# Head terms laid out in SBUF and moved straight into the operand stacks, in a six-layer transformer block on eight cores

## Chip, cores and metric

One Trainium2 chip, all 8 NeuronCores. The metric is the device time of one launch in microseconds (us), that of the slowest core; lower is better.

## What is computed

Four sequences of 512 tokens, width 512, pass through six residual sublayers: expert FFN, attention, expert FFN, second FFN, second attention, second FFN. The two attentions (32 heads of 16) are what the change touches:

```python
# first attention: one K and one V head shared by all 32 query heads
scores = jnp.einsum('bqhd,bkd->bhqk', q, k) * scale
scores = jnp.where(causal[None, None], scores + bias[None], -jnp.inf)
attn = jax.nn.softmax(scores, axis=-1)
out = jnp.einsum('bhqk,bkd->bqhd', attn, v).reshape(b, s, h)
...
# second attention: K and V for every head, ALiBi slopes by key position
scores = jnp.einsum('bqhd,bkhd->bhqk', q, k) * scale
scores = scores + alibi[None, :, None, :]
scores = jnp.where(causal[None, None, :, :], scores, jnp.float32(-1000000000.0))
```

`x` is (4, 512, 512) f32, `Wq` (512, 512), `Wkv` (512, 32), `w_qkv` (1536, 512).

## The kernel before, in words

Two cores share a sequence. Both compute the first attention for all 512 queries; in the second, each core has 256 queries and all 512 keys. Engines run hand-written instruction streams that meet at semaphores; DMAs are issued from SyncE's queue (SP) and some from GpSimd (POOL).

**Six terms.** Scores must be near f32 in bf16 products. Each q and k is split in three bf16 parts, high, mid and low: ScalarE copies the high part out of PSUM (`high`, L767 to L787), VectorE takes the rest (L988, L990), ScalarE copies mid from it (L787), VectorE subtracts for low (`low`, L974 to L993). Six products of parts are wanted, so the operand of a head has 6 x 16 rows of terms, then 6 rows that add the slope times the key position, then 3 rows that subtract the row's maximum: 105 rows. Such operands of four heads (one unit) make a stack: `Qs` and, in the second attention, `Ks`. The first attention's keys are one operand, `k_all`. There are 8 units and 6 stacks.

**Chunks.** Projections come in chunks of 8 heads (two units), 128 rows in the order (dimension, head): five items in the first attention (`HEAD0`: Q0, K, Q1, Q2, Q3), eight in the second (`HEAD1`: K0, Q0, ... K3, Q3). The parts of an item lie in `q_parts` or `k_parts`, double-buffered over chunks.

**Layout by way of DRAM.** `store_parts` (L365) sends a chunk's parts to the DRAM tensors `spread_q` and `spread_k` in three DMAs that repeat the parts into six terms; `load_stack` (L1247) waits until they have landed and loads a unit's stack, 105 rows, in one DMA. Slope rows were put into `spread_q` and `spread_k` ahead of it (L1338 to L1345). SP issues the stores of Q, GpSimd those of the second attention's K (L1238). From chunk 2 on, `high` waits until the store of two chunks earlier has landed (L777).

**A unit.** `max_scores` (L524) makes scores from the first 102 rows, VectorE reduces them to negated maxima (`maxima`, L995) and splits these in three (`split_max`), TensorE turns them (`max_rows`), ScalarE copies them out (`nm_rows`, `copy_max`, L789), SP moves them into the stack's last rows (`load_max`, L1257), and only then `scores` (L553) runs on all 105 rows, followed by the exponentials and the products with V. Maxima of units n+1 and n+2 are made beside unit n. VectorE's order at the start: the items' `low` up to `at.first` (Q2 in the first attention, K3 in the second), then maxima and split of unit 0, then the last item Q3. ScalarE's: all items, then nm_rows of unit 0.

**SP's order.** After the start's loads: the items of `HEAD0` (L1348: stores, and stack loads two at a time), then `units` (L1289): load_max of units 0 and 1, and in each unit n the load of stack n + 6, the packing of outputs (`pack`) and, at even n from 2, storing and loading the inverted sums. The queue is in order, so a wait holds all that follows.

Beside the first attention GpSimd splits the weights of later layers in high and low (`split_half`), with 512 KB loads and stores.

## Time and profile before

| what | us |
| --- | --- |
| median of 3 runs | 399.17 |
| lowest and highest run | 393.46, 403.8 |
| the profiled execution | 394.61 |
| its span on the slowest core, core 5 | 392.4 |
| spans of the eight cores | 381.1 to 392.4 |

| engine | busy us | share of the span |
| --- | --- | --- |
| TensorE | 295.2 | 75% |
| VectorE | 217.1 | 55% |
| ScalarE | 117.6 | 30% |
| GpSimd | 68.5 | 17% |

Durations come from the profiled execution; the 2.2 us between its time and its span lie around the first and last instruction. PE is TensorE, PEld its weight loads, DVE VectorE, ACT ScalarE, SPq SyncE's queue. L12 is line 12 of the program. Idle time of an engine that holds nobody costs nothing.

### The profile page before, as it was taken

How to read it: one execution, taken by the hardware profiler on the slowest of the kernel's cores; microseconds unless marked ns; L12 is line 12 of the kernel's file. 1: busy time of each engine (PE TensorE's matmuls, PEld its weight loads, DVE VectorE, ACT ScalarE, POOL GpSimd, SP SyncE). 2: the span in 40 equal slices, each digit the busy share in tenths (PEclk: the TensorE clock that was granted, in tenths of full speed). 3: DMA queues.
4: the chain of work that ended last, by engine and by line, in shares of the span. 5: the costliest groups of instructions: out<-in, count | busy, mean ns of one | idle time of the engine just before them, and what ended most of it. 6: DMA issues, size and time to landing. Idle time of an engine off the chain costs nothing.

```text
span 392.4 us, 5204 instructions; the slowest of 8 cores (381.1 to 392.4 us)
## 1 busy us (share of the span) xinstructions
PE 295.2 (75%) x1912; PEld 175.8 (45%) x1912; DVE 217.1 (55%) x629; ACT 117.6 (30%) x201; POOL 68.5 (17%) x72
## 2 busy tenths in 40 slices
PE   0777854507998899899599999993504988879596
PEld 0636842102333333245357777881202544445274
DVE  5679334804677878316988257054501578641842
ACT  5332231203665455730112103142101434441000
POOL 4000961545455600000200000044000000000000
PEclk9988995656999999999999979996855899987759
DMA  5961077793745210100500011067674262200001
GB/s 139 284 179 22 0 245 213 213 267 105 251 127 182 81 38 12 44 2 0 213 1 3 0 27 28 0 190 199 150 212 126 76 184 82 78 23 2 0 0 53
DMA packets 24336, 39.75 MB, mean 101 GB/s; under 512 B 5618, under 2 KB 14091, under 8 KB 24056
## 3 DMA queue, kind: packets, MB, share of 16 engines
q1 hardware_dynamic: 20760, 26.84, 24.2%
q0 software_dynamic: 3552, 12.58, 9.7%
q8 instruction: 15, 0.25, 0.3%
q14 instruction: 9, 0.07, 0.1%
HBM read 24.04 MB, written 13.39 MB: 95 GB/s over the span
## 4 chain that ended last, share of the span: by engine, by line
PE 42%; DVE 23%; DMA 21%; SPq 6%; issue 3%; ACT 3%; POOL 0%; ACTq 0%; DVEq 0%
DMA spread_q<-q_parts 11%; PE Y L388 11%; DVE neg_max L1004 7%; PE S L388 6%; PE Y L589 5%; DMA Qs<-nm_rows 4%; PE Y L538 3%; PE S L575 3%; SPq L374 2%; PE S L406 2%; PE S L567 2%; PE Y L461 2%; PE Y L414 2%; DMA w_b<-in_b_base 2%; PE Y L540 2%
## 5 line engine op out<-in xcount | busy, mean ns | idle before, releaser
L1004 DVE TENSOR_REDUCE neg_max<-Y 128x1 f32<-128x512 f32 (+3 forms) x136 | 81.4, 652 | 59.8 <-PE Y L540 59.5
L803 ACT ACTIVATE probs<-S 128x1024 f32<-128x1024 f32 (+1 forms) x80 | 62.0, 806 | 48.6 <-PE S L569 25.9
L589 PE MATMUL Y<-probs,vv 128*32 128x128 f32 (+5 forms) x512 | 40.1, 388 | 1.4 <-ACT probs L803 0.9
L575 PE MATMUL S<-Qs,k_all 105*128 105x512 bf16 x80 | 29.2, 398 | 14.4 <-DMA Qs<-nm_rows 13.5
L538 PE MATMUL Y<-k_all,Qs 102*128 102x128 bf16 (+3 forms) x128 | 31.2, 330 | 10.7 <-DMA Qs<-spread_q 10.0
L567 PE MATMUL S<-Qs,Ks 105*128 105x256 bf16 (+3 forms) x128 | 16.7, 257 | 16.2 <-DMA Qs<-nm_rows 16.2
L538 PE MATMUL Y<-Ks,Qs 102*128 102x256 bf16 (+1 forms) x64 | 19.5, 355 | 11.8 <-DMA Ks<-spread_k 6.8
L414 PE MATMUL Y<-ident,xhat 128*128 128x128 f32 x88 | 13.8, 304 | 17.2 <-DVE xhat L895 17.2
L575 PEld LDWEIGHTS S<-Qs,k_all 105*128 105x128 bf16 x80 | 8.0, 100 | 37.6 <-issue 21.2
L540 PE MATMUL Y<-causal,identb 128*128 128x128 bf16 (+2 forms) x88 | 23.3, 264 | 0.0
L538 PEld LDWEIGHTS Y<-k_all,Qs 102*128 102x128 bf16 x128 | 11.8, 103 | 25.2 <-issue 13.7
L374 POOL DMA_DIRECT2D spread_k<-k_parts x12 | 8.2, 683 | 74.7 <-DVE k_parts L993 74.7
L414 PEld LDWEIGHTS Y<-ident,xhat 128*128 128x128 f32 x88 | 11.0, 155 | 20.1 <-DVE xhat L895 10.0
L567 PEld LDWEIGHTS S<-Qs,Ks 105*128 105x128 bf16 x128 | 8.8, 106 | 23.2 <-issue 20.0
L904 DVE TENSOR_TENSOR act_low<-Y,act_high 128x512 fp32r<-128x512 f32 x14 | 9.1, 684 | 17.8 <-ACT act_high L738 17.8
L589 PEld LDWEIGHTS Y<-probs,vv 128*32 128x32 f32 x512 | 10.3, 109 | 18.3 <-ACT probs L803 9.4
L818 ACT COPY o_raw<-Y 128x512 f32<-128x512 f32 (+1 forms) x16 | 7.7, 479 | 31.2 <-PE Y L589 31.2
L738 ACT CAST act_high<-Y 128x512 fp32r<-128x512 f32 x14 | 7.6, 591 | 28.8 <-PE Y L414 28.7
L540 PE MATMUL Y<-causal_own,identb 128*128 128x256 bf16 (+1 forms) x48 | 16.0, 334 | 0.0
L1058 DVE RECIPROCAL den<-S 128x128 f32<-128x128 f32 x6 | 5.7, 952 | 18.1 <-PE S L598 18.1
L538 PEld LDWEIGHTS Y<-Ks,Qs 102*128 102x128 bf16 x64 | 6.4, 103 | 18.9 <-issue 8.9
L881 DVE BATCH_NORM_STATS2 ln_stats<-x 128x6 f32<-128x512 f32 x20 | 12.8, 680 | 2.9 <-DMA x<-in_x 2.9
(222 smaller groups left out, 631.3 us busy)
## 6 DMA issues: line engine op xcount, KB each, us to landing
Qs<-spread_q SPq DMA_DIRECT2D x8, 420.0 KB, 5.9
Ks<-spread_k SPq DMA_DIRECT2D x8, 420.0 KB, 6.6
Qs<-spread_q SPq DMA_DIRECT2D x8, 210.0 KB, 4.8
spread_q<-q_parts SPq DMA_DIRECT2D x4, 384.0 KB, 6.5
spread_k<-k_parts POOLq DMA_DIRECT2D x4, 384.0 KB, 6.2
x<-in_x SPq DMA_DIRECT2D x4, 256.0 KB, 5.1
staged<-in_w_q POOLq DMA_DIRECT2D x2, 512.0 KB, 8.8
w_q<-in_wq SPq DMA_DIRECT2D x1, 1024.0 KB, 9.9
```

The lines of the kernel that those rows point to most:

```text
L374: eng.dma_start(spread[c, row * HD:(row + count) * HD].rearrange("(i d) h t -> (d h) i t", d=HD), src).then_inc(out_sem, 16)
L388: last = pe.matmul(dst, a, b, start=start and i == 0, stop=stop and i == len(factors) - 1)
L414: last = pe.transpose(Y[t][:, k * P:(k + 1) * P], xhat[:, t, k * P:(k + 1) * P], ident[:])
L538: pe.matmul(view[:, i, :], queries(at, n)[0:MAX0, j, tile_of(qt)], keys(at, n, j, MAX0, slice(0, wide)), start=i == 0, stop=False)
L540: pe.matmul(view[:, :, wide - masked:wide], identb[:], mask[:].unsqueeze(1).broadcast_to([P, len(heads), masked]), start=False, stop=True) ...
L567: pe.matmul(bank[:, b, :], keys(at, n, j, USED, tile_of(kt)), queries(at, n)[:, j, kt * at.width:at.queries], start=b == 0, stop=False)
L575: last = pe.matmul(bank, keys(at, n, 0, USED, tile_of(kt)), queries(at, n)[:, :, tile_of(qt)], start=True, stop=qt != kt)
L589: last = pe.matmul(pO[32 * j:32 * (j + 1), kt * at.width:at.queries], v, probs_for(at, kt, j), start=kt == 0, stop=kt == QT - 1)
L803: act.activation(probs_of(at, kt, members), scores_view(at, i), ACT.Exp, scale=SCORE_SCALE).then_inc(s["exp_done"], 1)
L881: return dve.bn_stats(stats[:, t, :], x_of(tag)[:, t, :])
L904: dve.tensor_tensor(act_low[:, :, tile_of(t)], Y[t][:].rearrange("p (k q) -> p k q", k=KC), act_high[:, :, tile_of(t)].bitcast(F32), ALU.s ...
L1004: dve.tensor_reduce(neg_max[:, qt, heads[0]:heads[0] + m], turning[at.at[item] % 3][:, 0:m * wide].rearrange("p (h k) -> p h k", h=m), AX. ...
```

## The change

The parts' buffers get six slots an item in place of three, and ScalarE fills all six: after the high copy one more copy repeats it into two slots (of Q: 0, 3, 5; of K: 0, 1, 2), after the mid copy one repeats it into one slot. A counter `again_done` tells of the repeats. `load_heads` then moves a head's 16 partitions (every eighth) with their six slots into 96 rows of a stack, inside SBUF, four DMAs a unit. `store_parts`, `spread_q` and `spread_k` are gone. Slope terms go through one small DRAM tensor, from which each Q stack gets 6 rows; the second attention's key rows of all stacks are written once, between the attentions. There are five stacks in place of six, so inside unit n the load is that of stack n + 5. SP loads Q, GpSimd the second attention's K. The high copy of a chunk from 2 on waits until both stacks of two chunks earlier are loaded. `k_all` gets its own place, and the first attention's keys go there in one DMA.

```diff
-STACKS = 6
+STACKS = 5
 PARTS = 3
-SLOPE0 = 6 * HD
-MAX0 = SLOPE0 + 6
+TERMS = 6
+SLOPE0 = TERMS * HD
+MAX0 = SLOPE0 + TERMS
...
-        (q_parts0,), (q_parts1, k_parts1) = shared([("q_parts0", [P, 2 * PARTS, SEQ], BF16)],
-                                                   [("q_parts1", [P, 2 * PARTS, OWN_SEQ], BF16), ("k_parts1", [P, 2 * PARTS, SEQ], BF16)])
+        (q_parts0,), (q_parts1, k_parts1) = shared([("q_parts0", [P, 2 * TERMS, SEQ], BF16)],
+                                                   [("q_parts1", [P, 2 * TERMS, OWN_SEQ], BF16), ("k_parts1", [P, 2 * TERMS, SEQ], BF16)])
...
-        (k_all, v_first, vv0, k_parts0, slope_rows), (vv1,) = shared(
-            [("k_all", [USED, SEQ], BF16), ("v_first", [KV_COLS, SEQ], F32), ("vv0", [P, QT, HD, 2], F32),
-             ("k_parts0", [3 * HD, 2, SEQ], BF16), ("slope_rows", [HEADS, USED - SLOPE0, SEQ], BF16)],
+        k_all = sb("k_all", [USED, SEQ], BF16)
+        (key_rows, v_first, vv0, k_parts0, slope_rows), (vv1,) = shared(
+            [("key_rows", [4, SEQ], F32), ("v_first", [KV_COLS, SEQ], F32), ("vv0", [P, QT, HD, 2], F32),
+             ("k_parts0", [HD, TERMS, SEQ], BF16), ("slope_rows", [HEADS, TERMS, SEQ], BF16)],
...
-        spread_q = {"m_": dram("spread_q0", (CHUNKS, USED, CH, SEQ), BF16),
-                    "h_": dram("spread_q1", (CHUNKS, USED, CH, OWN_SEQ), BF16)}
-        spread_k = dram("spread_k", (CHUNKS, USED, CH, SEQ), BF16)
+        slope_dram = dram("slope_terms", (TERMS, HEADS, SEQ), BF16)
...
+        Q_TERMS, K_TERMS = ((0, 3, 5), (1, 4), (2,)), ((0, 1, 2), (3, 4), (5,))
+
+        def term(at, kind, c, i):
+            buffer, wide = slice(TERMS * (c % 2), TERMS * (c % 2 + 1)), at.queries if kind == "Q" else SEQ
+            if not at.own_k:
+                slots = q_parts0[:, buffer] if kind == "Q" else k_parts0
+            else:
+                slots = (q_parts1 if kind == "Q" else k_parts1)[:, buffer]
+            return slots[:, i, 0:wide]
...
-            loads = 2 if at.own_k else 1
-            eng.wait_ge(AT[at.tag]["loaded"][n % STACKS], (n // STACKS + 1) * loads * 16)
-
-        def store_parts(eng, at, i, kind, c):
-
+            eng.wait_ge(AT[at.tag]["loaded"][n % STACKS], (n // STACKS + 1) * (UH + 1) * 16)
+            if at.own_k:
+                eng.wait_ge(AT[at.tag]["keys_loaded"][n % STACKS], (n // STACKS + 1) * UH * 16)
+
+        def terms_done(eng, at, i):
             eng.wait_ge(AT[at.tag]["lo_done"], i + 1)
-            parts = chunk_parts(at, kind, c)
-            for row, first, count in ((0, 0, 3), (3, 1, 2), (5, 2, 1)):
-                if kind == "Q":
-                    src, spread, out_sem = parts[:, 0:count, :], spread_q[at.tag], AT[at.tag]["spread_out"][c % 2]
-                else:
-                    src, spread, out_sem = parts[:, first:first + 1, :].broadcast_to([P, count, SEQ]), spread_k, AT[at.tag]["keys_out"][c % 2]
-                eng.dma_start(spread[c, row * HD:(row + count) * HD].rearrange("(i d) h t -> (d h) i t", d=HD), src).then_inc(out_sem, 16)
+            eng.wait_ge(AT[at.tag]["again_done"], 2 * (i + 1))
+
+        def stack_free(eng, at, n):
+            if n >= STACKS:
+                eng.wait_ge(AT[at.tag]["s_ready"], (n - STACKS + 1) * len(at.pieces))
+
+        def load_heads(eng, at, n, kind, stack, out_sem):
+            for j in range(UH):
+                h, buffer = (n % 2) * UH + j, TERMS * (n // 2 % 2)
+                parts = q_parts0 if not at.own_k else q_parts1 if kind == "Q" else k_parts1
+                eng.dma_start(stack[0:SLOPE0, n % STACKS, j, :], parts[h::CH, buffer:buffer + TERMS, :]).then_inc(out_sem, 16)
...
-                pe.wait_ge(s["kv_in"], 2 * 16)
+                pe.wait_ge(s["kv_in"], 16)
...
+                            pe.wait_ge(keys1_in, 16)
...
+                    if c >= 2:
+                        for n in (2 * c - 4, 2 * c - 3):
+                            if kind == "Q":
+                                act.wait_ge(s["loaded"][n], (UH + 1) * 16)
+                            else:
+                                act.wait_ge(s["keys_loaded"][n], UH * 16)
+                    src = head_bank(at, i)[rows, 0:wide]
+                    if at.own_k:
+                        col = c + (CHUNKS if kind == "K" else 0)
+                        act.activation(term(at, kind, c, slots[0][0]), src, ACT.Identity, bias=b_qk1[:, col:col + 1]).then_inc(s["hi_done"], 1)
+                    else:
+                        act.copy(term(at, kind, c, slots[0][0]), src).then_inc(s["hi_done"], 1)
+                    act.wait_ge(s["hi_done"], i + 1)
+                    act.copy(terms(at, kind, c, slots[0][1:]), term(at, kind, c, slots[0][0]).unsqueeze(1).broadcast_to([rows.stop, 2, wide])
+                             ).then_inc(s["again_done"], 1)
                     if not at.own_k and kind == "K":
-                        act.copy(k_all[0:3 * HD, :], head_bank(at, i)[0:3 * HD, :]).then_inc(s["hi_done"], 1)
                         act.copy(v_first[V0:KV_COLS, :], head_bank(at, i)[V0:KV_COLS, :]).then_inc(s["v_in"], 1)
-                        mid, left = k_parts0[:, 0, :], rest[0:3 * HD, :]
-                    else:
-                        if c >= 2:
-                            act.wait_ge(s["spread_out" if kind == "Q" else "keys_out"][c % 2], PARTS * 16)
-                        wide = at.queries if kind == "Q" else SEQ
-                        src = head_bank(at, i)[:, 0:wide]
-                        if at.own_k:
-                            col = c + (CHUNKS if kind == "K" else 0)
-                            act.activation(part(at, kind, c, 0), src, ACT.Identity, bias=b_qk1[:, col:col + 1]).then_inc(s["hi_done"], 1)
-                        else:
-                            act.copy(part(at, kind, c, 0), src).then_inc(s["hi_done"], 1)
-                        mid, left = part(at, kind, c, 1), rest[:, 0:wide]
                     act.wait_ge(s["rest_done"], i + 1)
-                    act.copy(mid, left).then_inc(s["mid_done"], 1)
+                    act.copy(term(at, kind, c, slots[1][0]), rest[rows, 0:wide]).then_inc(s["mid_done"], 1)
+                    act.copy(term(at, kind, c, slots[1][1]), rest[rows, 0:wide]).then_inc(s["again_done"], 1)
...
+                        dve.wait_ge(s["again_done"], 2 * i)
...
-                for i, (kind, c) in enumerate(HEAD1):
-                    if kind == "K":
-                        store_parts(pool, ATT1, i, kind, c)
+                for n in range(UNITS):
+                    terms_done(pool, ATT1, HEAD1.index(("K", n // 2)))
+                    if n == 0:
+                        pool.wait_ge(AT["m_"]["out_done"], QT)
+                    stack_free(pool, ATT1, n)
+                    load_heads(pool, ATT1, n, "K", Ks1, AT["h_"]["keys_loaded"][n % STACKS])
...
-                    s, c, heads = AT[at.tag], n // 2, slice((n % 2) * UH, (n % 2 + 1) * UH)
-                    if n >= STACKS:
-                        sp.wait_ge(s["s_ready"], (n - STACKS + 1) * len(at.pieces))
-                    sp.wait_ge(s["spread_out"][c % 2], PARTS * (c // 2 + 1) * 16)
-                    sp.dma_start(queries(at, n), spread_q[at.tag][c, :, heads, :]).then_inc(s["loaded"][n % STACKS], 16)
-                    if at.own_k:
-                        sp.wait_ge(s["keys_out"][c % 2], PARTS * (c // 2 + 1) * 16)
-                        sp.dma_start(Ks1[:, n % STACKS], spread_k[c, :, heads, :]).then_inc(s["loaded"][n % STACKS], 16)
+                    s, stack = AT[at.tag], Qs1 if at.own_k else Qs0
+                    stack_free(sp, at, n)
+                    terms_done(sp, at, head_items(at).index(("Q", n // 2)))
+                    load_heads(sp, at, n, "Q", stack, s["loaded"][n % STACKS])
+                    sp.dma_start(stack[SLOPE0:MAX0, n % STACKS], slope_dram[:, n * UH:(n + 1) * UH, 0:at.queries]).then_inc(s["loaded"][n % STACKS], 16)
...
-                for c in range(CHUNKS):
-                    for tag in spread_q:
-                        sp.dma_start(spread_q[tag][c, SLOPE0:USED].rearrange("k h t -> h k t"),
-                                     slope_rows[c * CH:(c + 1) * CH, :, 0:spread_q[tag].shape[3]]).then_inc(got_rows, 16)
-                sp.wait_ge(keys_in, 3 * 16)
-                for c in range(CHUNKS):
-                    sp.dma_start(spread_k[c, SLOPE0:USED], k_all[SLOPE0:USED, :].unsqueeze(1).broadcast_to([USED - SLOPE0, CH, SEQ])
-                                 ).then_inc(keys1_in, 16)
+                sp.dma_start(slope_dram.rearrange("k h t -> h k t"), slope_rows[:]).then_inc(got_rows, 16)
                 s = AT["m_"]
-                sp.wait_ge(got_rows, 2 * CHUNKS * 16)
-                for i, (kind, c) in enumerate(HEAD0):
-                    if kind == "K":
-                        sp.wait_ge(s["mid_done"], i + 1)
-                        sp.dma_start(k_all[3 * HD:5 * HD, :], k_parts0[0:2 * HD, 0, :]).then_inc(s["kv_in"], 16)
-                        sp.wait_ge(s["lo_done"], i + 1)
-                        sp.dma_start(k_all[5 * HD:6 * HD, :], k_parts0[0:HD, 1, :]).then_inc(s["kv_in"], 16)
-                        load_stack(ATT0, 0)
-                        load_stack(ATT0, 1)
-                    else:
-                        store_parts(sp, ATT0, i, kind, c)
-                        if 0 < c and 2 * c < STACKS:
-                            load_stack(ATT0, 2 * c)
-                            load_stack(ATT0, 2 * c + 1)
+                sp.wait_ge(got_rows, 16)
+                load_stack(ATT0, 0)
+                terms_done(sp, ATT0, HEAD0.index(("K", 0)))
+                sp.dma_start(k_all[0:SLOPE0, :], k_parts0[:]).then_inc(s["kv_in"], 16)
+                for n in range(1, STACKS):
+                    load_stack(ATT0, n)
                 units(ATT0)
...
-                sp.wait_ge(keys1_in, CHUNKS * 16)
+                sp.dma_start(Ks1[SLOPE0:USED].rearrange("k n j t -> k (n j) t"),
+                             k_all[SLOPE0:USED, :].unsqueeze(1).broadcast_to([USED - SLOPE0, STACKS * UH, SEQ])).then_inc(keys1_in, 16)
...
-                for i, (kind, c) in enumerate(HEAD1):
-                    if kind == "Q":
-                        store_parts(sp, ATT1, i, kind, c)
-                        for n in (2 * c, 2 * c + 1):
-                            if n < STACKS:
-                                load_stack(ATT1, n)
+                for n in range(STACKS):
+                    load_stack(ATT1, n)
```

On SP, around the first attention's start, before (`q_parts` are the parts, `spread_q` the DRAM tensor, `Qs` the stacks, `nm_rows` the maxima, which `load_max` moves):

```order
L374 DMA spread_q<-q_parts 128x3x512
L374 DMA spread_q<-q_parts 128x2x512
L374 DMA spread_q<-q_parts 128x512
L1351 DMA k_all<-k_parts 32x512
L1353 DMA k_all<-k_parts 16x512
L1252 DMA Qs<-spread_q 105x2048 x2
...
L1252 DMA Qs<-spread_q 105x2048 x2
L374 DMA spread_q<-q_parts 128x3x512
L374 DMA spread_q<-q_parts 128x2x512
L374 DMA spread_q<-q_parts 128x512
L1260 DMA Qs<-nm_rows 3x16x128 x2
```

and with the change, from the same place on:

```order
L388 DMA Qs<-q_parts 96x1x512 x4
L1271 DMA Qs<-slope_terms 6x2048
L1359 DMA k_all<-k_parts 96x1x512
L388 DMA Qs<-q_parts 96x1x512 x4
L1271 DMA Qs<-slope_terms 6x2048
...
L388 DMA Qs<-q_parts 96x1x512 x4
L1271 DMA Qs<-slope_terms 6x2048
L1276 DMA Qs<-nm_rows 3x16x128 x2
```

Stores and loads of whole stacks ahead of the maxima became loads of heads alone, five stacks of them.

On ScalarE, items K2 and Q2 of the second attention, before:

```order
L782 ACTIVATE k_parts<-Y,b_qk 128x512 [waits h_keys_out0,h_proj]
L787 CAST k_parts<-rest 128x512 [waits h_rest_done]
L782 ACTIVATE q_parts<-S,b_qk 128x256 [waits h_spread_out0,h_proj]
L787 CAST q_parts<-rest 128x256 [waits h_rest_done]
```

and with the change:

```order
L796 ACTIVATE k_parts<-Y,b_qk 128x512 [waits h_keys_loaded1,h_keys_loaded0,h_proj]
L800 COPY k_parts<-k_parts 128x1024 [waits h_hi_done]
L805 CAST k_parts<-rest 128x512 [waits h_rest_done]
L806 CAST k_parts<-rest 128x512
L796 ACTIVATE q_parts<-S,b_qk 128x256 [waits h_loaded1,h_loaded0,h_proj]
L800 COPY q_parts<-q_parts 128x2x256 [waits h_hi_done]
L805 CAST q_parts<-rest 128x256 [waits h_rest_done]
L806 CAST q_parts<-rest 128x256
```

Two copies became four, and the first waits for two loaded stacks in place of one store.

## Rows read from the trace of the kernel before

**Rows 1.** Windows by stage: busy us (x instructions) of each engine, PEclk, DMA share, GB/s.
```profile
64.50:90.00 25.50, 9.37 (x43) 4.09 (x43) 11.16 (x22) 2.65 (x4) 9.80 (x8) 0.57 0.86 262
...
272.00:299.50 27.50, 8.21 (x37) 4.45 (x37) 7.89 (x16) 1.03 (x3) 0.65 (x2) 0.62 0.72 205
```

**Rows 2.** Waits: who waited for whom, us in total, times, longest.
```profile
PE S L567 <- DMA Qs<-nm_rows: 16.2, 2, 15.4
```

**Rows 3.** Chain of waits, first start: start us, us, what.
```profile
51.18 7.85 DMA spread_q<-q_parts
...
83.88 6.12 DMA Qs<-nm_rows
```

**Rows 4.** Chain of waits, second start.
```profile
268.61 12.21 DMA spread_q<-q_parts
...
294.81 4.75 DMA Qs<-nm_rows
```

**Rows 5.** Timeline of ScalarE, first start: start us, us, engine, line, what, [idle before].
```profile
47.26 0.59 ACT L784 CAST q_parts<-S 128x512 bf16<-128x512 f32 x1 [2.63 <-PE S L388]
...
74.06 0.25 ACT L795 CAST nm_rows<-Y 48x128 bf16<-48x128 f32 x1
```

**Rows 6.** Timeline of ScalarE, second start.
```profile
254.03 0.69 ACT L782 ACTIVATE k_parts<-S,b_qk 128x512 bf16<-128x512 f32 x1 [0.88 <-PE S L388]
...
256.06 0.47 ACT L782 ACTIVATE q_parts<-S,b_qk 128x256 bf16<-128x256 f32 x1
257.58 0.41 ACT L787 CAST q_parts<-rest 128x256 bf16<-128x256 f32 x1 [1.05 <-DVE rest L988]
...
282.23 0.25 ACT L795 CAST nm_rows<-Y 24x128 bf16<-24x128 f32 x1
```

**Rows 7.** Timeline of VectorE, first start.
```profile
56.21 0.82 DVE L993 TENSOR_TENSOR q_parts<-rest,q_parts 128x512 bf16<-128x512 f32 x1 [0.76 <-ACT q_parts L787]
...
65.62 6.22 DVE L1004 TENSOR_REDUCE neg_max<-Y 128x4 f32<-128x512 f32 x11 [3.76 <-PE Y L540]
...
72.73 0.19 DVE L1021 TENSOR_TENSOR nm_parts<-nm_rest,nm_parts 128x16 bf16<-128x16 f32 x1
```

**Rows 8.** Timeline of VectorE, second start.
```profile
273.08 0.69 DVE L1004 TENSOR_REDUCE neg_max<-Y 128x2 f32<-128x512 f32 x1 [2.75 <-PE Y L540]
...
276.77 1.89 DVE L1004 TENSOR_REDUCE neg_max<-Y 128x1 f32<-128x512 f32 x3 [1.50 <-PE Y L540]
...
279.30 0.17 DVE L1021 TENSOR_TENSOR nm_parts<-nm_rest,nm_parts 128x8 bf16<-128x8 f32 x1
```

**Rows 9.** The tile slope_rows: duration ns min/median/max, first and last start, forms.
```profile
L821 ACT COPY slope_rows<-slope_parts x1: 4030/4030/4030, 4.8 to 4.8; 32x4608 bf16<-32x4608 bf16 x1
```

**Rows 10.** Single lines, DMA issues: duration ns min/median/max, first and last start.
```profile
L1252 SPq DMA_DIRECT2D Qs<-spread_q x16: 339/418/1105, 59.0 to 314.5; - x16
L1260 SPq DMA_DIRECT2D Qs<-nm_rows x16: 757/780/848, 83.9 to 348.6; - x16
...
L374 POOL DMA_DIRECT2D spread_k<-k_parts x12: 570/727/775, 257.2 to 272.1; - x12
```

**Rows 11.** DMA view: queue, count, KB each, median us from issue to landing.
```profile
x_own<-x SPq DMA_DIRECT2D x4, 128.0 KB, 2.6
...
w_q_cut<-cut_low POOLq DMA_DIRECT2D x2, 512.0 KB, 8.9
...
k_all<-k_parts SPq DMA_DIRECT2D x1, 16.0 KB, 6.7
```

**Rows 12.** Timeline of SP's queue, first start.
```profile
50.22 1.47 SPq L374 DMA_DIRECT2D spread_q<-q_parts  x3
```

**Rows 13.** Chain of waits inside the second attention.
```profile
320.92 2.76 DMA inv<-sums
...
348.55 1.88 DMA Qs<-nm_rows
```

**Rows 14.** Waits of SP's queue: us in total, times, longest.
```profile
SPq L1260 <- ACT nm_rows L795: 64.3, 13, 14.1
```

36 lines of the change are left out of this document (17 added, 19 removed).

## The prediction

> **What bounds the kernel now.** I read the windows by stage first, to see where the busiest engine stands still. From 64.5 to 90 us TensorE works 9.4 of 25.5 us while the DMA engines are 86% busy, and from 272 to 299.5 us it works 8.2 of 27.5 us with DMA at 72% [rows 1]. These are the two attention starts. The list of waits names what it stands for: `Qs<-nm_rows`, the rows of maxima, 15.4 us at once in the second start [rows 2]. That transfer is tiny, so the question is what stands ahead of it, which the chain of waits answers. In the first start three stores of q_parts to DRAM follow each other, each holding the next (the first took 7.85 us), and only then comes the 6.12 us of nm_rows [rows 3]. The second start has the same, with a store of 12.21 us [rows 4]. The link is the SyncE (SP) queue: `load_stack` waits there for a store to land, and `load_max(0)` is behind it. ScalarE had nm_rows ready at 74.06 + 0.25 = 74.3 us [rows 5], but SP issued its transfer at 83.88, and the scores began when it had landed, at 90.0 [rows 3]. In the second start it was ready at 282.5 us [rows 6], went out at 294.81 and landed at 299.6 [rows 4]. So some 22 us are pure queueing. The rest hangs on landed stores too: VectorE began the first unit's maxima at 65.62 and at 273.08 us [rows 7, 8].
>
> **Removed.** All stores of terms to DRAM (768 KB for a chunk of full width, by the shapes) and every wait for them. SP's twelve start transfers (eight of slope rows, four of key rows) become one; the change of ScalarE's slope_rows copy from 4608 to 3072 elements shortens it. Both lie before 45 us, beside other work: nothing.
>
> **Added: copies.** Each item of terms gets two more copies on ScalarE. One of 512 elements takes 0.59 us [rows 5]; one of 4608 bf16 elements took 4.03 us [rows 9], so (4.03 - 0.59) / 4096 = 0.84 ns an element, and the doubled first term costs 0.59 + 0.43 = 1.02 us. A mid copy and its repeat cost 0.6 us each, the repeat beside VectorE's last subtraction. For Q of half width: 0.47 for the first term, 0.6 for its repeat (again 512 elements), 0.41 for each mid copy [rows 6].
>
> **Added: issues.** A stack is four head transfers and one for the slopes, in place of one. SP's issue of one lies between 0.42 us (Qs<-spread_q) and 0.78 us (nm_rows, whose rows also change partition) [rows 10]. I take 0.6, since the new ones change their shape too, and 0.4 for the slopes: 2.8 us a stack. GpSimd's issues took 0.73 us [rows 10], so 2.9 us a stack of keys. From an issue's start to its landing I have 2.6 us (x_own<-x, 128 KB inside SBUF on an idle queue) and 6.7 us (k_all<-k_parts, 16 KB from 16 partitions behind stores) [rows 11]. I take 4 in the first start, where GpSimd's weights share the engines, and 3 in the second.
>
> The three stores of one chunk went out within 1.5 us [rows 12] and all had landed 7.85 us after the last issue began [rows 3], 2.6 us each if they were paid one by one; transfers overlap, and a latency isn't paid for each. The Trainium skill (DMA: Bandwidth & Descriptors, Rules for kernel authors) speaks against the change: coalesce, since under 64 KB one pays mostly overhead; it puts the fixed cost near 2 us each. Paid one after the other, 16 transfers would cost over 32 us and eat the gain; the stores above speak for a latency that overlaps.
>
> **First start.** Q0's first copy starts at 47.26 [rows 5]; + 0.59 + 1.02 + 0.6 + 0.8 (VectorE's subtraction [rows 7]) = 50.3 us, where the stores had begun at 50.22 [rows 12]: nothing lost. SP: stack 0 until 53.1, the shared keys 53.7, stack 1 until 56.5, landed at 60.5. Only then may Q2 overwrite its buffer: 0.6 + 1.0 + 0.6 + 0.7 = 2.9, so 63.4. Maxima and split of unit 0 took from 65.62 to 72.9 [rows 7], 7.3 us: now until 70.7. Stacks 2 and 3 (Q1's terms at 57.0 [rows 7], + 5.6 of issues, + 4 = 66.6) are in by then, which Q3 needs. Q3's rest 0.7, mid 0.6, its repeat 0.6 and nm_rows 0.25: 72.9 us, against 74.3. SP is free (stack 4 was issued by 66.2), so load_max goes out at once. Its landing took 6.12 us behind loads and 1.88 us on a quiet queue late in the kernel [rows 3, 13]; I take 4.4: scores at 77.3 instead of 90.1, **-12.8 us**. All low ends (0.42, 2.6, 1.9) give 72, or -18; all high ends (0.78, 6.7, 6.1) give 83, or -7.
>
> **Second start.** K0 from 254.03 [rows 6]: 0.7 + 1.0 + 0.6 + 0.7 = 257.1. GpSimd issues two stacks of keys in 5.8 us, the last from 262.2, landed 265.2. ScalarE reaches K2 after two pairs of 2.8 + 1.7 us at 263.0 and waits until 265.2; Q2 follows at 268.0 (its stacks: SP from 258.7, 5.6 us, landed 267) and ends at 269.8. K3 needs key stacks 2 and 3: last issue from 268.0, landed 271.0; its terms are there at 274.0. VectorE then starts the maxima, 0.9 us later than before. Maxima and split took 6.4 us, to 279.5 [rows 8], with 1.5 us of a wait for TensorE inside [rows 8], of which I count 1.3 as over by now: 279.1. Q3: rest 0.5, mid 0.4, its repeat 0.4, nm_rows 0.25: 280.7, against 282.5. SP is free; landing 2.5 (1.88 quiet, 4.75 behind loads [rows 4, 13]): scores at 283.2 instead of 299.6, **-16.4 us**. Low ends (0.57 a GpSimd issue, 2.6, 1.9): -20; high ends (0.78, 6.7, 4.75): -10.
>
> **Later.** Each attention still loads three stacks inside its units, now 2.8 us of SP's time each, ahead of `pack` and the next `load_max`. SP's waits for nm_rows at that line sum to 64.3 us over 13 times [rows 14], 4.9 us each, so they fit. One does not: unit 2 now loads stack 7 between storing and loading the inverses. In the second attention that store had landed 2.76 us after 320.92 [rows 13]; SP comes back 0.4 + 2.8 us after it: **+0.5 us**, at most +3 over both attentions. With five stacks a load goes out one unit later, still over two units before its use: nothing. Without that cover it would cost a landing, 3 us, for each of three loads. TensorE's granted clock was 0.57 and 0.62 of full speed in the two gaps [rows 1]; shorter gaps may help, but I count nothing.
>
> **Sum.** -12.8 - 16.4 + 0.5 = -28.7. The profiled execution took 394.61 us (span 392.4), so 365.9. It lies 4.6 us under the median of the runs shown (399.17) and 1.2 over their lowest (393.46); I place the forecast about halfway up, at **368 us**.
>
> **Rivals.**
> 1. *The transfers themselves bind, not their issue.* A head is read from 16 partitions that lie 8 apart. At 0.86 busy the engines moved 262 GB/s [rows 1], some 305 at full. If such a source gets half, 96 KB take 0.65 us, and a Q and K pair of the second attention (144 KB) 0.97 us against 0.73 of issue: 16 pairs cost 3.9 us more, and the first start, shared with the weights, some 3 more. Time 373, or 375 counted from the median as above. Against it: no row of before reads so at speed, so this is open. The Trainium skill (SBUF — State Buffer, Door 1: The DMA port swizzle) says that bandwidth depends on how many of 16 ports the partitions reach; by its formula such a head reaches 8.
> 2. *GpSimd's weight traffic takes the stores' place in the first start.* One of its 512 KB stores took 8.9 us there [rows 11]. If landings stay above 6 us, that start gains 4 instead of 12.8: 377. Against it: that was with the stores of terms beside it.
> 3. *Slower than before.* Chunks 2 and 3 are copied over buffers that must have been loaded, so ScalarE and VectorE now stand behind 16 head transfers in the first start and 32 in the second. The first breaks even where Q3 may start at 80.1: (80.1 - 50.3) / 16 = 1.9 us a transfer. The second breaks even with K3 at 284.4: (284.4 - 257.1) / 32 = 0.85. Together they lose above some 1.2 us a transfer: at 1.5 it is +21 and -6, 409 to 414 us. For it: 16 rows took 6.7 us. Against: they stood behind 768 KB.
> 4. *The change doesn't do what it says*: the first scores wait for DRAM again, by the slope rows' transfer. It is 24 KB a stack; 2 us at most, 370.
>
> **Chances.** Forecast 0.70, rival 1 0.13, rival 2 0.08, rival 3 0.05 (0.03 of it slower by over 2%), rival 4 0.04. Low ends together give 394.6 - 38 = 357, high ends 394.6 - 17 + 3 = 381, with part of the median's distance 384: range 357 to 384. A measurement here tells about 2%, 8 us. Faster 0.91, same 0.06, slower 0.03.
>
> **What would show it.** Right: no DMA of q_parts on the chain of waits; first maxima near 63.4 and 274; nm_rows at 72.9 and 280.7 with SP's issue right behind; first scores at 77 and 283; units as long as before. Wrong: ScalarE's copies of Q2, K2 or K3 held by loads beyond 63, 267 or 273 us (rivals 1, 3); nm_rows ready in time but landing after 5 us or more (rival 2); a unit of either attention longer by over 1 us.

## The result, and the profile after

The changed kernel took 376.39 us (median of 4 runs, 375.82 to 379.93), the kernel before 401.13 (median of 4 runs beside it, 393.46 to 403.8). The ratio is 0.952, with a 95% interval of 0.936 to 0.967: faster, by 5% and not by the 8% that 368 us meant. Its profiled execution took 376.8 us, with a span of 374.6 on the slowest core. Some runs of most kernels are some per cent longer, often with the cores of a die at a granted clock near 0.83; the ratios leave such runs out, so that 0.952 is not 376.39 / 401.13, and in such a profile only the other cores are compared.

The slowest core alone proved a poor witness here, so I read the same six starts on each of the eight cores: the first copy of Q0, the first copy of nm_rows, the first exponential, the first copy of K0 in the second attention, and there nm_rows and the exponential again. The stages between them, in us, means of the cores:

```
kernel    to Q0  Q0-nm_rows  -first exp  middle  K0-nm_rows  -first exp  to the end  span
before     45.9     26.8        17.0      165.6     25.6        15.8        89.8     386.5
after      46.0     30.5         4.2      170.1     23.4         3.6        92.7     370.4
change     +0.1     +3.7       -12.8       +4.5     -2.2       -12.2        +2.9     -16.1
```

The queueing behind the stores is gone, 12.8 and 12.2 us. But 3.7 us came back ahead of nm_rows in the first start, 4.5 between the first scores and the second start, and 2.9 behind it. On the slowest core of each run the second start, up to the first scores, shortened by 20.0 us, from 45.7 (core 5 of before) to 25.6 (core 6 of after), since core 5 of before stood longest there.

The windows that answer to [rows 1], on core 6, from Q1's last term to the first scores and from K2 to the second scores (us, then busy us and instructions of PE, PEld, DVE, ACT, POOL, then granted clock, DMA share, GB/s):

```profile
57.00:82.50 25.50, 10.59 (x43) 4.14 (x43) 15.46 (x23) 6.88 (x10) 12.83 (x11) 0.50 0.61 184
266.00:282.70 16.70, 10.47 (x48) 5.75 (x47) 10.90 (x22) 9.10 (x17) 4.91 (x10) 0.75 0.42 123
```

DMA went from 86% and 72% busy to 61% and 42%. The chain of waits through the first start, core 6, where [rows 3] stood:

```profile
55.70 0.93 DVE q_parts L1009
56.63 0.31 SPq L1359
...
58.92 0.60 SPq L388
59.56 4.88 DMA Qs<-slope_terms
...
64.55 0.59 ACT q_parts L798
65.17 1.04 ACT q_parts L800
66.21 0.53 ACT q_parts L805
66.83 2.88 DVE q_parts L1009
69.71 6.06 DVE neg_max L1020 x11
75.80 1.93 DVE nm_parts L1031
...
80.16 0.17 ACT nm_rows L814
80.34 2.09 DMA Qs<-nm_rows
```

No store of q_parts is left. nm_rows goes out as soon as it is written, and lands in 2.09 us in place of 6.12. In its stead stand stack 1's issues and landing, and two VectorE instructions of 2.88 and 1.93 us that take 0.69 and 0.19 elsewhere. Timelines of SP's queue around stacks 0 and 1, and of GpSimd beside those two instructions:

```profile
49.79 4.13 SPq L388 DMA_DIRECT2D Qs<-q_parts  x4
53.97 2.25 SPq L1271 DMA_DIRECT2D Qs<-slope_terms  x1
56.32 0.62 SPq L1359 DMA_DIRECT2D k_all<-k_parts  x1
57.04 2.48 SPq L388 DMA_DIRECT2D Qs<-q_parts  x4
```

```profile
66.83 2.34 POOL L1215 TENSOR_TENSOR cut_low<-staged,cut_high 128x1024 fp32r<-128x1024 f32 x1
...
75.34 2.33 POOL L1215 TENSOR_TENSOR w_v_low<-staged,w_v_high 128x1024 fp32r<-128x1024 f32 x1
```

Stack 0 took SP 6.4 us where the steady cost, seen in stack 1, is 2.5 + 0.5. GpSimd had sent three transfers of 512 KB at 49.4 to 51.7. On the eight cores 40 of SP's 512 head issues took over 1 us, each of them within 10 us of such a transfer; of the 256 that were further off none took over 0.88. The second start went nearly as worked out (ScalarE, then GpSimd's queue):

```profile
266.78 0.69 ACT L796 ACTIVATE k_parts<-Y,b_qk 128x512 bf16<-128x512 f32 x1 [0.85 <-DMA Ks<-k_parts]
...
271.83 0.68 ACT L796 ACTIVATE k_parts<-S,b_qk 128x512 bf16<-128x512 f32 x1
...
280.39 0.25 ACT L814 CAST nm_rows<-Y 24x128 bf16<-24x128 f32 x1
```

```profile
260.54 4.09 POOL L388 DMA_DIRECT2D Ks<-k_parts  x8 [69.29 <-DVE k_parts L1009]
```

Inside the first attention one unit is long on most cores, the one in which stack 7 is loaded between the store and the load of the inverses. On core 6, SP's queue:

```profile
116.13 0.43 SPq L1293 DMA_DIRECT2D inv<-sums  x1
116.69 3.68 SPq L388 DMA_DIRECT2D Qs<-q_parts  x4
120.41 0.49 SPq L1271 DMA_DIRECT2D Qs<-slope_terms  x1
120.94 0.68 SPq L1302 DMA_DIRECT2D den<-inv  x1
```

and VectorE, which needs den before it can go on with the next maxima:

```profile
127.97 0.69 DVE L1054 TENSOR_TENSOR oT<-oT,den 128x512 f32<-128x512 f32 x1 [3.31 <-DMA den<-inv]
128.70 2.44 DVE L1061 CAST act_high<-oT 128x512 fp32r<-128x512 f32 x1
```

A wait of 3.3 us and a stall of some 2 us (the same cast takes 0.43 undisturbed; GpSimd subtracted from 127.99 to 130.86), and then the granted clock: 0.66 in the window from 130 to 140 us, against 1.00 in the windows on either side. The interval between the nm_rows around that unit was 17.0 us; an undisturbed one is 10.0.

### The profile page after: what moved, and what is told of

The parts are those of the page before. It is cut to its first block, busy times and chain, and to the rows that moved or that the text cites. A ratio compares the mean times of both kernels' runs of the same rounds, so it can differ in the third digit from the quotient of the medians.

```text
span 374.6 us, 5291 instructions; the slowest of 8 cores (362.0 to 374.6 us)
## 1 busy us (share of the span) xinstructions
PE 298.7 (80%) x1912; PEld 177.0 (47%) x1912; DVE 223.4 (60%) x629; ACT 133.2 (36%) x227; POOL 77.1 (21%) x92
## 4 chain that ended last, share of the span: by engine, by line
PE 47%; DVE 27%; DMA 10%; SPq 7%; ACT 5%; issue 3%; ACTq 0%; DVEq 0%
PE Y L402 12%; DVE neg_max L1020 9%; PE S L402 7%; PE Y L603 5%; PE Y L552 4%; DMA den<-inv 3%; PE S L589 3%; SPq L388 3%; PE S L581 2%; PE Y L554 2%; PE Y L475 2%; DMA Qs<-slope_terms 2%; PE S L420 2%; DMA inv<-sums 2%; DMA w_b<-in_b_base 2%
## 5 line engine op out<-in xcount | busy, mean ns | idle before, releaser
L552 PE MATMUL Y<-k_all,Qs 102*128 102x128 bf16 (+3 forms) x128 | 33.5, 348 | 18.5 <-DVE neg_max L1020 13.1
L388 POOL DMA_DIRECT2D Ks<-k_parts x32 | 16.2, 514 | 95.9 <-DVE k_parts L1009 70.8
L589 PE MATMUL S<-Qs,k_all 105*128 105x512 bf16 x80 | 30.3, 413 | 1.2 <-ACT probs L822 0.7
L552 PEld LDWEIGHTS Y<-k_all,Qs 102*128 102x128 bf16 x128 | 12.4, 108 | 35.4 <-DVE neg_max L1020 18.2
L552 PE MATMUL Y<-Ks,Qs 102*128 102x256 bf16 (+1 forms) x64 | 20.4, 367 | 10.0 <-DVE neg_max L1020 10.0
L554 PE MATMUL Y<-causal,identb 128*128 128x128 bf16 (+2 forms) x88 | 24.6, 280 | 0.0
L589 PEld LDWEIGHTS S<-Qs,k_all 105*128 105x128 bf16 x80 | 8.2, 103 | 25.2 <-ACT probs L822 10.3
L923 DVE TENSOR_TENSOR act_low<-Y,act_high 128x512 fp32r<-128x512 f32 x14 | 9.1, 685 | 14.7 <-ACT act_high L753 14.7
L753 ACT CAST act_high<-Y 128x512 fp32r<-128x512 f32 x14 | 7.6, 590 | 26.5 <-PE Y L428 26.4
L1054 DVE TENSOR_TENSOR oT<-oT,den 128x512 f32<-128x512 f32 (+1 forms) x6 | 3.3, 558 | 19.8 <-DMA den<-inv 19.8
L1253 POOL MEMSET vv<- 128x512 f32 x4 | 2.0, 551 | 58.4 <-PE Y L402 58.4
## 6 DMA issues: line engine op xcount, KB each, us to landing
w_o<-in_wo SPq DMA_DIRECT2D x1, 1024.0 KB, 15.2
```

The source lines that it names most:

```text
L388: eng.dma_start(stack[0:SLOPE0, n % STACKS, j, :], parts[h::CH, buffer:buffer + TERMS, :]).then_inc(out_sem, 16)
L552: pe.matmul(view[:, i, :], queries(at, n)[0:MAX0, j, tile_of(qt)], keys(at, n, j, MAX0, slice(0, wide)), start=i == 0, stop=False)
L554: pe.matmul(view[:, :, wide - masked:wide], identb[:], mask[:].unsqueeze(1).broadcast_to([P, len(heads), masked]), start=False, stop=True) ...
L589: last = pe.matmul(bank, keys(at, n, 0, USED, tile_of(kt)), queries(at, n)[:, :, tile_of(qt)], start=True, stop=qt != kt)
L923: dve.tensor_tensor(act_low[:, :, tile_of(t)], Y[t][:].rearrange("p (k q) -> p k q", k=KC), act_high[:, :, tile_of(t)].bitcast(F32), ALU.s ...
```

## Experiments

Each kernel is the changed one with the edit shown, unless it says otherwise. "Start" is Q0 to nm_rows and "landing" nm_rows to the first exponential, as in the table; "fifth interval" is the one just named, and "pair" the sum of the two around the same place in the second attention (before 15.9, after 18.2). The means are over all eight cores, or over as many as the row says. The time is the median of all runs of that kernel.

```
kernel               start  landing  middle  to the end  pair  span   time     ratio to before
before                26.8    17.0    165.6     89.8     15.9  386.5
after                 30.5     4.2    170.1     92.7     18.2  370.4  376.39   0.952 (0.936-0.967)
e1_swap               31.1     4.1    167.8     93.1     18.0  369.1  376.69
e2_hold               27.2     3.9    173.4     90.9     18.5  368.1  375.67
e3_three              23.6     7.7    169.4     91.8     18.8  366.0  370.51
e4_before_five        26.8    14.6    167.9     90.9     18.0  385.7  398.64
e5_wo_late (6 cores)  29.6     4.2    169.6     90.5     16.2  366.8  376.43   0.939 (0.930-0.948)
e6_three_hold         21.9     4.4    172.7     91.6     17.8  364.0  379.78
e7_no_low (6 cores)   28.7     4.0    163.2     92.4     18.8  360.7  365.95   0.919 (0.912-0.925)
e8_contig (4 cores)   30.9     4.0    168.4     91.5     18.1  369.3  385.56
e9_pieces (4 cores)   26.5     6.6    164.9     91.6     18.5  364.0  380.50
e10_slope_first       30.8     4.0    168.7     92.1     18.7  368.1  378.36   0.956 (0.940-0.972)
e11_best              22.6     4.0    169.3     90.0     15.7  358.4  370.77   0.922 (0.908-0.935)
e12_all_swap (6)      22.9     4.3    167.0     89.4     14.4  357.3  365.48   0.917 (0.909-0.925)
```

The kernel before ran beside each group: beside e1 to e4 with a median of 402.18, beside e5 to e8 of 398.8, beside e9 to e11 of 400.09, beside e12 of 400.19. There is one profile of each kernel, and a stage's mean carries a scatter: in kernels whose first attention is the same up to there (after, e1_swap, e5_wo_late) the start lay between 29.6 and 31.1, and in those whose second attention is the same (after, e2, e3, e6, e7, e9) the stage to the end lay between 90.9 and 92.7. Single cores differ by up to 8 us in the middle. For e4, e6, e8 and e9 the stages speak and the times don't.

**The order in SP's queue.**

```diff
+                        if n % 2 == 0 and n >= 2:
+                            load_inverses(at, n // 2 - 1)
                         if n + STACKS < UNITS:
                             load_stack(at, n + STACKS)
-                        if n % 2 == 0 and n >= 2:
-                            load_inverses(at, n // 2 - 1)
```

> Only the order in SP's queue differs from the changed kernel: in each even unit the load of the inverses goes out before the five transfers of stack n + 5, not behind them. Theory 'queue order' (unit 2 loads stack 7 between storing and loading the inverses, so VectorE gets den late, and with it the next maxima): the two intervals of nm_rows around that unit in the second attention sum to 19.3 us in the profile of the changed kernel on most cores against 15.2 before; here 15 to 16. In the first attention the interval of 14.7 to 17 us on five cores falls to 12 to 13. Time 4 to 6 us under the changed kernel, some 371. Rival 'collisions and traffic' (GpSimd's splitting and the bytes of the load themselves): the bytes stay, so under 1 us in all, and den still lands over 5 us after its issue.

The time did not move (376.69), so the sum of this theory is wrong. In the second attention the pair stayed at 18.0: there it was not the order alone. The 8 KB store took 4.3 us to land with nothing between (core 6: begun at 299.30, den issued at 303.56). The fifth interval in the first attention fell from 13.9 to 11.5 us on the mean, and the middle by 2.3, but this doesn't show that it was the order there: in e5_wo_late, whose first attention is that of the changed kernel without the swap, the same interval was 11.8.

**Five stacks alone.** In the kernel before, `STACKS = 5` in place of 6, with the terms still going by DRAM.

> The kernel before with five stacks instead of six, all terms still by DRAM: one part of the change alone. Theory: a stack fewer costs nothing by itself, since loads go out over two units before their use; within 1 us of the kernel before (the single load of a stack is one issue of 0.42 us). Rival 'the sixth stack was cover': unit 2 loads stack 7 here too, between storing and loading the inverses, by one transfer of 192 KB; if the bytes and not the issues delay den, this kernel is 3 to 6 us slower than before.

The time can't be told from that of before (398.64; beside it before ran at 393.76 to 404.35), and the mean span is 385.7 against 386.5. But the pair is 18.0 as in the changed kernel, against 15.9 with six stacks, and that with two issues of 0.4 us where the change has nine. So the missing sixth stack lengthens the pair by itself, and not by the number of issues. den went out 3.1 us after the store here, as before (3.0, means of the cores), and still VectorE waited 1.2 to 2.5 us for it on six cores, where it had waited over 0.5 on one: what came late was den's landing, with stack 7's transfers ahead of it. That it was their bytes is argued. From nm_rows to the first exponential both starts are shorter here, by 2.4 and 1.9 us (14.6 and 13.9), with one stack less to load ahead of nm_rows, so a part of the 12.8 and 12.2 us of the change comes from having five stacks and not from the stores that went.

**The bytes beside it.**

```diff
-                        if at.own_k and 1 <= n <= KC:
-                            if n == 1:
+                        if at.own_k and 3 <= n <= KC + 2:
+                            if n == 3:
```

(and `n - 3` for `n - 1` in the two slices of w_o1)

> The changed kernel, with the eight transfers of w_o1's parts (w_v<-w_o_cut, 256 KB each) issued in units 3 to 6 of the second attention instead of 1 to 4. Theory 'bytes, not order' (it is the traffic of w_o1's parts together with the stacks loaded in units 0, 1 and 2 that makes the 8 KB store of the inverses land late, which leaves TensorE idle until its clock halves): den's transfer is issued 2.8 us after the store of the inverses instead of 4.3, the two intervals of nm_rows around it sum to 15 to 16 us instead of 18.1 (mean of eight cores), and the time falls by 2 to 3 us. Rival: the extra issues in SP's queue; then the sum stays at 17 to 18 and the time within 1 us.

The pair came down to 16.2, as the theory has it, and the stage to the end from 92.7 to 90.5. The store now landed within 1.7 to 2.6 us on every core, against 2.9 to 4.8 in the changed kernel, so the bytes did hold it. But the delay between store and load did not fall to 2.8 (core 2: 4.1), since stack 7's five issues stand between them until 297.08:

```profile
293.03 0.42 SPq L1293 DMA_DIRECT2D inv<-sums  x1
...
297.12 0.67 SPq L1302 DMA_DIRECT2D den<-inv  x1
```

VectorE still waited 1.59 us there: with the bytes gone the order binds, which the last kernel below takes away too. The time moved by less than the measurement tells.

**GpSimd held back.**

```diff
                 for i in range(len(HALVES)):
+                    if i == 1:
+                        pool.wait_ge(AT["m_"]["rows_out"], 1)
                     split_half(i)
```

> GpSimd holds its weight splitting from the second half matrix on until the first unit's nm_rows is out; all else is the changed kernel. Theory 'GpSimd takes the first start's rest' (its 512 KB transfers before SP's head loads, its two tensor instructions beside VectorE's low terms and nm_parts): Q0's copy to nm_rows takes 32 to 33 us on five cores of the changed kernel; here 27 on all, SP's four issues 2.5 us in every stack, no VectorE subtraction of 2.9 us. The splitting then lies in the units, where it meets the maxima as often as before, so the total falls by 2 to 4 us. Rival 'the issues and landings of the heads themselves': nm_rows stays within 1 us of where it was, ScalarE's copy of Q2 is still held past 63 us. If the splitting is missed later, the middle part up to the second start grows by over 5 us and the total with it.

nm_rows came at 27.2 us on the mean, between 26.6 and 27.7 on all cores, as expected, where the changed kernel had 26.7 to 27.9 on three cores and 31.8 to 33.3 on five. But ScalarE's copy of Q2 was still held (15.6 us after Q0's, against 17.1, and 12.0 before), as the rival has it, since the first half matrix's stores were not held: on core 6 stack 0's four issues took 3.96 us again. Where GpSimd's transfers were gone the issues were short: stack 4's, behind three of them in the changed kernel, and here (core 6 of both)

```profile
69.74 4.13 SPq L388 DMA_DIRECT2D Qs<-q_parts  x4
```

```profile
68.91 2.46 SPq L388 DMA_DIRECT2D Qs<-q_parts  x4
```

The hold also took away the two stalls on VectorE (core 6):

```profile
66.74 0.69 DVE L1009 TENSOR_TENSOR q_parts<-rest,q_parts 128x512 bf16<-128x512 f32 x1 [0.97 <-ACT q_parts L805]
67.35 6.13 DVE L1020 TENSOR_REDUCE neg_max<-Y 128x4 f32<-128x512 f32 x11
73.51 0.19 DVE L1031 CAST nm_parts<-neg_max 128x16 bf16<-128x16 f32 x1
```

The middle gave the 3.3 us back, so the time stayed (375.67), where 2 to 4 us less had been expected.

**GpSimd's subtraction left out.** The low parts of the second attention's weights are zeros here, so that part of the computation is missing.

```diff
-                    pool.tensor_tensor(l, staged[:], h.bitcast(F32), ALU.subtract).then_inc(split1, 1)
+                    pool.memset(l.bitcast(F32), 0.0).then_inc(split1, 1)
```

> The changed kernel, with GpSimd's subtraction of each half matrix (2.34 us, ten times) replaced by a fill with zeros: the low parts of the second attention's weights are left out. DMA traffic is the same. Theory 'GpSimd's reads of SBUF stall VectorE': no VectorE instruction of 128x16 lasts over 0.5 us beside that line, Q0's copy to nm_rows falls from 30.5 (mean) to 27 or 28, the middle part from 170.0 to 165 to 167, the time by 4 to 7 us. Rival 'GpSimd's bytes': the transfers stay and come even a little earlier, so the start stays at 30 or more and the middle within 1 us.

The bytes stayed and the middle fell from 170.1 to 163.2 us, below that of before, and the start by 1.8. The whole gained 3.3% in ratio. "Over 0.5 us" did occur: beside the fill, which takes 0.95 us, a 128x16 instruction took up to 0.77, and beside the copy of 1.04 us, still there, up to 1.04.

**The same work in pieces.**

```diff
-                    pool.tensor_copy(h, staged[:]).then_inc(split1, 1)
+                    for k in range(KC):
+                        pool.tensor_copy(h[:, k, :], staged[:, k, :]).then_inc(split1, 1)
```

(the subtraction likewise, and the counts of split1 times KC)

> The changed kernel; GpSimd's copy and subtraction of each half matrix are cut in four instructions each (128x256 in place of 128x1024), same work. Leaving the subtraction out brought the first start from 30.5 to 28.4 us and the middle from 170.1 to 165.6 (means of eight cores). Theory 'an instruction of VectorE that meets one of GpSimd waits for its end' (a 128x16 subtraction took 2.20 us beside the 2.35 of GpSimd's, against 0.2 alone): pieces of some 0.6 us hold VectorE for 0.7 at most, so no 128x16 instruction lasts over 1 us, the start is 28.5 to 29.5, the middle 166 to 168, and the time 3 to 5 us less. Rival 'the port is shared by the byte': the same bytes cost the same stalls, only spread over more instructions; start and middle within 1 us of the changed kernel, or longer by the 60 instructions more.

On the four cores of the table start 26.5 and middle 164.9. The longest 128x16 instruction, with GpSimd's subtraction now 2.76 us in four pieces (tile nm_parts, core 1 of after and of this kernel):

```profile
L1035 DVE CAST nm_parts<-nm_rest x16: 173/180/2211, 70.2 to 322.8; 128x16 bf16<-128x16 f32 x8, 128x8 bf16<-128x8 f32 x8
```

```profile
L1035 DVE CAST nm_parts<-nm_rest x16: 173/179/657, 69.2 to 319.7; 128x16 bf16<-128x16 f32 x8, 128x8 bf16<-128x8 f32 x8
```

2.21 us became 0.66: a stall lasts at most one GpSimd instruction, whatever its bytes. The excess of these instructions over their usual 0.2 us summed to 2.3 us a core before, 4.7 after, 2.7 here. The first start lost part of its gain to a longer landing (6.6), so start and landing together went from 34.7 to 33.1. Nor is all of the gain that of the stalls: Q2's copy came 14.7 us after Q0's here, in place of 17.1. The Trainium skill (SBUF — State Buffer, Who interferes with whom) has this as a lock on a shared port pair: a VectorE instruction with two inputs in SBUF, against a GpSimd one that reads SBUF, or a VectorE instruction in a mode that uses both ports, which a cast can enter, against any of GpSimd; the first to be issued has the pair for the whole instruction, and the other blocks. The rows agree: 2.88 us beside 2.34, and 0.66 us beside pieces of 0.69.

**A third buffer of terms.**

```diff
-(q_parts0,), (q_parts1, k_parts1) = shared([("q_parts0", [P, 2 * TERMS, SEQ], BF16)],
+(q_parts0,), (q_parts1, k_parts1) = shared([("q_parts0", [P, 3 * TERMS, SEQ], BF16)],
...
-                    if c >= 2:
-                        for n in (2 * c - 4, 2 * c - 3):
+                    deep = 2 if at.own_k else 3
+                    if c >= deep:
+                        for n in (2 * (c - deep), 2 * (c - deep) + 1):
```

> Three buffers of terms instead of two in the first attention: Q2 is copied without a wait for loads, Q3 waits for stacks 0 and 1 only. Theory 'the buffer wait costs': in the changed kernel ScalarE stood 8.4 us before Q2's first copy (64.55 us) for slope and head loads of stacks 0 and 1; here Q2 starts by 58 and nm_rows comes 3 to 5 us earlier, total 3 to 5 us less. Rival 'hidden': the maxima of the first unit (VectorE, until 76) come after stack 0 has landed in any case, and VectorE's low terms of Q2 only move ahead of them, so nm_rows moves by under 1 us and the total by nothing that can be seen.

Q2's copy came 9.3 us after Q0's instead of 17.1, nm_rows 6.9 us earlier. Half of it stayed: the landing grew from 4.2 to 7.7 us, since nm_rows now goes out right behind stack 4 and three transfers of GpSimd's. On core 1 (chain of waits):

```profile
70.72 6.61 DMA Qs<-nm_rows
```

The kernel took 370.51 us beside 376.69 for e1_swap and 375.67 for e2_hold on the same chip: of the single edits that compute everything, the only one whose gain shows in the time (by its stages e9_pieces may gain as much, 364.0 us of span on four cores against 366.0). The buffers fit without more SBUF, since the second attention's tiles in that place are larger.

**Third buffer and hold.** Both of those edits.

> Three term buffers in the first attention and GpSimd's splitting held until the first nm_rows, both earlier edits together. Alone, three buffers brought Q0's copy to nm_rows from 30.5 us (mean of eight cores) to 23.6, and its landing went from 4.2 to 7.7 us between nm_rows and the first exponential; the hold alone gave 27.2 and 4.0. If those 7.7 are stack 4's and GpSimd's transfers ahead of nm_rows: here 21 to 23 for the first and 4 to 5 for the second. The middle part paid 3 us for the hold and pays it here too, so the time is 368 to 371, as with three buffers alone. Rival (start is now bounded by the copies and maxima themselves): 23.6 stays.

21.9 and 4.4, and stack 4 is still issued right ahead of nm_rows (core 1: until 67.44, nm_rows at 67.53). So it was GpSimd's traffic that held the landing. The middle again paid for it (172.7).

**Where the heads are read from.**

```diff
-                eng.dma_start(stack[0:SLOPE0, n % STACKS, j, :], parts[h::CH, buffer:buffer + TERMS, :]).then_inc(out_sem, 16)
+                eng.dma_start(stack[0:SLOPE0, n % STACKS, j, :], parts[h * HD:(h + 1) * HD, buffer:buffer + TERMS, :]).then_inc(out_sem, 16)
```

> Each head's terms are read from 16 partitions that lie side by side, in place of 16 that lie 8 apart (so the heads' dimensions are mixed up, which leaves time alone). Theory: the source's partitions don't bind, since the issue of 0.6 us per transfer is longer than its bytes take; both starts within 1 us of the changed kernel. Rival 1 of the prediction (spread partitions at half rate, or here the reverse: neighbouring ones share a port) shows as a start that is 2 us or more shorter, or longer.

Not the theory: K0 to nm_rows in the second start went from 23.4 to 25.2 us on its four cores, and key heads took longer to land (line L388 on GpSimd, core 4 of after and of this kernel):

```profile
DMA to landing us min/median/max: 2.0/2.4/4.2
```

```profile
DMA to landing us min/median/max: 2.5/3.1/5.0
```

So the source's partitions do count, but those 8 apart are the better choice of the two. Rival 1 of the prediction had asked whether they bind; in the changed kernel K2 and K3 came earlier than worked out, so they did not. The Trainium skill (SBUF — State Buffer, Door 1: The DMA port swizzle) counts ports reached; by its formula 16 neighbours reach 4 and 16 that lie 8 apart reach 8. The trace agrees in the sign. The size is 0.7 us of landing for half the ports, far from double.

**Slope rows first.**

```diff
+                    sp.dma_start(stack[SLOPE0:MAX0, n % STACKS], slope_dram[:, n * UH:(n + 1) * UH, 0:at.queries]).then_inc(s["loaded"][n % STACKS], 16)
                     terms_done(sp, at, head_items(at).index(("Q", n // 2)))
                     load_heads(sp, at, n, "Q", stack, s["loaded"][n % STACKS])
```

> The changed kernel; each stack's slope rows are loaded from DRAM before SP waits for the terms, not behind its four heads. Rival 4 of the prediction (slope rows hold the start, up to 2 us) says: ScalarE's copy of Q2 starts 2 us or more earlier, and start one falls from 30.5 to 28.5 or less. Theory (the issues and landings of the heads bind, the slopes cost their issue of 0.5 us behind each): some 0.5 to 1 us less for the two starts together, nothing to be seen in the time (within 1.5 us).

Start 30.8 against 30.5, second start 23.0 against 23.4: the slopes cost their issue, and rival 4 is out, although the chain names `Qs<-slope_terms`. It was only the last of five transfers to land.

**Together.** Three buffers, w_o1 late, pieces, slopes first.

> Together: three term buffers in the first attention, w_o1's parts loaded in units 3 to 6, GpSimd's splitting in four pieces, slope rows first. By the means of the single runs over eight cores: first start and landing 34.7 to 31 (three buffers), middle 170 to 167 (pieces), the two intervals in the second attention 18.2 to 16 (w_o1), slopes 0.5: the sum is 9 us, spans of 361 on the mean and a time of 365 to 369, 0.91 to 0.925 of the kernel before. Rival: each edit only moves the stall to the next place (the splitting meets the maxima elsewhere, TensorE's clock falls there), then it stays at 369 to 373, as three buffers alone.

0.922 of before, where the changed kernel had 0.952 in its own runs and 0.956 with the slopes first. Start and landing 26.6 in place of 34.7, pair 15.7. The middle did not move (169.3), since its fifth interval was now 15.2 us on the mean. So the last kernel added the swap, which with w_o1 late takes both causes of a late den away:

> The last kernel (three buffers, w_o1's parts late, splitting in pieces, slope rows first), and in each even unit the load of the inverses ahead of the load of stack n + 5. In that kernel the interval of nm_rows around unit 2 of the first attention is still 10.9 to 17.4 us, 15.2 on the mean of eight cores (10.0 undisturbed): on the slowest, den<-inv is issued 4.8 us after the inverses' store began, behind four head transfers that took 3.88 us in place of 2.5, lands 8.4 us later, and VectorE stands 4.65 us, TensorE 3.8. Alone in the changed kernel this order brought that interval from 14.0 to 11.6 on the mean. Theory 'order in the first attention': here 11 to 12, the middle part 165 to 166 in place of 169.3, the time 3 us less (361 to 366 undisturbed). Rival 'the bytes of GpSimd's w_base loads hold den whatever its place': the interval stays at 14 or more, the time within 1 us.

In the second attention den now went out 2.3 us after the store on the mean, VectorE waited 0.14 us for it at most, and the pair is 14.4: bytes and order together were what had held it. In the first attention the rival's number came, but not its cause: the interval is 14.7, and the time the same within its interval (0.917, 0.909 to 0.925, against 0.908 to 0.935), yet on four of the eight cores VectorE doesn't wait for den at all, and the wait is elsewhere. On core 2 the stack's issues and `pack` stand behind three transfers of GpSimd's (w_k and w_o's parts, not w_base), sent from 109.21 on:

```profile
107.82 0.65 SPq L1306 DMA_DIRECT2D den<-inv  x1
108.52 0.48 SPq L1273 DMA_DIRECT2D Qs<-slope_terms  x1
109.11 2.65 SPq L389 DMA_DIRECT2D Qs<-q_parts  x4
111.81 2.35 SPq L1290 DMA_DIRECT2D sums<-o_raw  x1
```

An issue of `sums<-o_raw` that takes 0.59 elsewhere took 2.35. nm_rows, ready at 113.8, went out at 114.77, and TensorE stood 3.35 us for its landing:

```profile
120.71 0.61 PE L590 MATMUL S<-Qs,k_all 105*128 105x512 bf16 x1 [3.35 <-DMA Qs<-nm_rows]
```

TensorE did 1.36 us of work in the 4 us from 116, its granted clock was 1.00 there and 0.57 in the next 4, and VectorE stood 5.27 us for it. What of the landing is `pack`'s and what is GpSimd's was not separated, and a kernel with GpSimd's transfers moved in the first attention was not tried.

## Why the prediction was right or wrong

**The bound and its removal: right.** The first scores stood behind landed stores. They do no more, nm_rows is issued at once (0.03 us after its copy), and the landing of 4.4 us was 2.1 and that of 2.5 was about 2. The stages that held the queueing lost 12.8 and 12.2 us on the mean of the cores, of which having five stacks gives 2.4 and 1.9 by itself (e4_before_five).

**First start, -12.8: a size, wrong in two terms.** On the slowest cores it was -7.0 (first copy to scores 35.85 us on core 6, 42.88 on core 5 of before), on the mean of eight -9.1, at the small end of the range. The step "SP: stack 0 until 53.1 ... stack 1 until 56.5, landed at 60.5" is the first: SP needed 6.4 us for stack 0, as its issues wait while GpSimd's large transfers are under way (4.13 us beside them, 2.46 without), and 4.9 for the last landing, so Q2 began 17.8 us after Q0 in place of 13.2. Three buffers show what that hold was worth, 6.9 us of start, of which 3.4 stay. The second is "Maxima and split took 7.3 us: now until 70.7" with Q2's subtraction at 0.7: 8.7 and 2.9 us, by GpSimd's subtractions, which now fall on just these instructions. I had read GpSimd only as a source of bytes (rival 2). The hold, the missing subtraction and the pieces show what it costs as an engine: from Q2's copy to nm_rows the mean is 13.4 us in the changed kernel and 11.6, 11.7 and 11.8 in those three, so some 1.7 us. The rest of what the hold and the pieces gained, 1.5 and 2.4 us, is an earlier Q2. Rival 2's own sign, a landing of over 5 us, did not appear in the changed kernel. It did once nm_rows came earlier, with three buffers.

**Second start, -16.4: right in mechanism, and its terms were on the dear side.** -20.0 on the slowest cores and -14.4 on the mean. K2 began 9.6 us after K0 (worked out: 11.2), K3 14.7 (17.0), and nm_rows came at 23.3 (26.7): an issue on GpSimd took 0.51 us and not 0.73, and landings were 2.4. The mean is below the forecast because the other cores of before had less to lose there: 41.4 us from K0 to the first exponential, against 46.9 on core 5.

**"Later, +0.5, at most +3 over both attentions": the step that failed.** Middle +4.5 and end +2.9. The fact was there, that unit 2 loads stack 7 between the store and the load of the inverses. Two things were missed. The issues are 4.2 us and not 2.8 in the first attention, with GpSimd's transfers in flight; in the second they are 3.0, but the store itself landed after 4.0 us in place of 3.0 on the mean of the cores. And the wait is not paid once: VectorE's wait starves TensorE, whose granted clock then falls. On core 6 den went out 4.5 us after its store began, where that core took 3.0 before, and the pair took 19.0 us in place of 15.3. The windows behind den's issue at 307.37:

```profile
308.00:310.00 2.00, 2.00 (x22) 0.94 (x21) 0.00 (x0) 1.01 (x3) 0.00 (x0) 1.00 0.25 82
310.00:312.00 2.00, 0.03 (x1) 0.00 (x0) 1.75 (x4) 0.00 (x0) 0.00 (x0) 0.96 0.49 100
312.00:314.00 2.00, 1.22 (x11) 0.43 (x12) 2.00 (x5) 0.00 (x0) 0.00 (x0) 0.50 0.59 183
```

TensorE did 0.03 us of work in the second of them, and the clock was 0.50 in the third and up to 318. And "with five stacks a load goes out one unit later: nothing" was wrong for the same reason: five stacks alone lengthen the pair by 2.1 us. With w_o1's bytes away and the load of the inverses ahead the pair fell to 14.4, under that of before. Of the middle's 4.5 us GpSimd's stalls fit some 2, 4.7 us a core for 2.3, and the middle falls below that of before once they are cut or gone. What the rest is stays open: the order was not shown to be it, as the long interval shortens without the swap too. That the shift of GpSimd's splitting against the units is why its stalls grew was only argued.

**Clock, counted as nothing:** the gaps are shorter, and the granted clock is 0.50 in the first, lower than 0.57, and 0.75 in the second, higher than 0.62; what the 0.75 gave back was not priced, and leaving out the loss inside the units was wrong.

**Rival 3, slower above 1.2 us a transfer:** steady issues were 0.6 and 0.51. It was never near.

**The sum.** -28.7 was forecast for the span; it came out at -17.8 between the slowest cores and -16.1 on the mean. By the mean the misses are 3.7 us (first start), 2.0 (second) and 6.9 ("later"). The time of 376.39 lies in the range, 8 us over the forecast; the kernel before ran at 401.13 in these runs, 6.5 us above its profiled execution, which hid part of the miss.

## What to carry to other kernels

When a wait goes, price the whole run of the program up to the next barrier and not the stretch alone: of 27 us won in the two starts 11 came back, 7 of them behind the starts, where the change left most of the work as it was. Ask of every engine that shares ports with the one on the path when its long instructions will fall after the shift, and cut them in pieces if they cannot be moved; and look whether a freed buffer pays for one more stage, which here took 6 us off the time by itself. Read stages on all cores before putting a number to them, since the slowest core of each run is not slow in the same place.

## What was not expected of the hardware

- A VectorE instruction of 0.2 us took up to 2.35 us beside one of GpSimd (2.34 us), and up to 0.77 when that was cut into four of about 0.7. It struck copies with one input in SBUF as well as subtractions with two.
- A short stall costs more than itself: after 0.03 us of work between 310 and 312 us (core 6), TensorE's granted clock stood at 0.50 from 312 to 318, and a unit of 6.4 us took 11.4.
- SP's issue of a transfer is no constant: 0.59 us with no transfer of GpSimd's about, up to 2.57 (core 3) while three of its transfers of 512 KB are under way, and the same for a tiny one (slopes, 2.25 us for 24 KB).
- Sixteen partitions side by side as a source: 3.1 us to land in the median, against 2.4 for sixteen that lie 8 apart.
